# Who waits for the dispatches' scatters, and who writes their padding rows

**Profile.** One profiled execution on the slowest core, in us unless ns is written; L12 is line 12 of the kernel. 1 busy time (PEld: TensorE's weight loads), 2 busy tenths in 40 slices (PEclk: granted clock), 3 DMA queues, 4 the chain that ended last, 5 costly groups with the idle time before them and its releaser, 6 DMA issues. The chain is left out here.

```text
span 2150.9 us, 52256 instructions
## 1 busy us (share of the span) xinstructions
PE 1726.3 (80%) x16077; PEld 1197.8 (56%) x16077; DVE 1545.2 (72%) x4552; ACT 1421.2 (66%) x3231; POOL 1428.3 (66%) x1538
## 2 busy tenths in 40 slices
PE   6999999799999367777745878777874499999974
PEld 3555555587877245555532445444543377777753
DVE  5888888578887546666644888888875488888854
ACT  5777777488888345555504998888874377777750
POOL 4555656368888637767771588887877277776765
PEclk9999999699999679999956999999886699999985
DMA  5100000311111346666561111211101677777738
GB/s 114 28 0 0 0 0 1 84 62 45 46 45 47 88 138 192 176 171 178 151 243 30 38 60 59 88 59 48 54 30 40 179 235 228 227 231 228 231 115 357
DMA packets 169841, 233.73 MB, mean 109 GB/s; under 512 B 60032, under 2 KB 131957, under 8 KB 162190
## 3 DMA queue, kind: packets, MB, share of 16 engines
q1 hardware_dynamic: 142446, 172.32, 27.2%
q0 software_dynamic: 26880, 52.27, 7.3%
q10 hardware_dynamic: 288, 6.42, 0.7%
HBM read 155.37 MB, written 79.23 MB: 109 GB/s over the span
## 5 line engine op out<-in xcount | busy, mean ns | idle before, releaser
L2596 POOL DMA_INDIRECT expert_out<-moe_yr,moe_to x448 | 496.7, 1109 | 263.0 <-DVE moe_yr L2575 139.0
L1149 POOL DMA_INDIRECT expert_rows<-d_row,d_pos x392 | 384.0, 979 | 106.3 <-issue 89.8
L2511 ACT ACTIVATE moe_ah<-moe_hps,moe_w 128x512 f32<-128x512 f32 (+1 forms) x336 | 230.2, 685 | 208.3 <-PE moe_hps L2461 204.7
L2552 DVE TENSOR_TENSOR moe_hl<-moe_ah,moe_hh 128x512 fp32r<-128x512 f32 (+1 forms) x336 | 235.6, 701 | 100.2 <-ACT moe_hh L2516 94.4
L1369 PE MATMUL scales_ptps<-ident,scales_pr 113*128 113x113 f32 x512 | 99.5, 296 | 100.5 <-DVE scales_sc L1477 50.0
L550 POOL TENSOR_TENSOR window_pr<-window_pr,window_rc 113x392 f32<-113x392 f32 x128 | 108.9, 851 | 106.9 <-DVE window_rc L494 106.8
L2459 PE MATMUL moe_hps<-moe_xh,moe_w 128*128 128x512 f32 (+1 forms) x336 | 138.3, 412 | 35.6 <-DMA moe_w<-moe_split 31.1
L2471 PE MATMUL moe_yps<-moe_hh,moe_w 128*128 128x512 f32 (+1 forms) x336 | 145.0, 432 | 0.9 <-DVE moe_hl L2552 0.9
L1369 PEld LDWEIGHTS scales_ptps<-ident,scales_pr 113*128 113x128 f32 x512 | 60.8, 150 | 150.6 <-POOL scales_pr L1608 64.2
L2447 PE MATMUL moe_xps<-ident,moe_xb 128*128 128x128 f32 x448 | 73.5, 289 | 87.7 <-DMA moe_xb<-expert_rows 87.4
L538 POOL TENSOR_TENSOR window_sc<-window_sc,window_mx 113x392 f32<-113x392 f32 x128 | 107.8, 842 | 49.8 <-DVE window_mx L468 48.8
(11 more groups left out here) (283 smaller groups left out, 5052.8 us busy)
## 6 DMA issues: line engine op xcount, KB each, us to landing
moe_w<-moe_split SPq DMA_DIRECT2D x56, 1026.5 KB, 5.3
moe_xb<-expert_rows SPq DMA_DIRECT2D x112, 264.0 KB, 3.1
moe_w<-moe_split SPq DMA_DIRECT2D x56, 449.5 KB, 3.6
c_yy<-expert_out SPq DMA_DIRECT2D x28, 448.0 KB, 6.4
final_yy<-expert_out SPq DMA_DIRECT2D x28, 448.0 KB, 6.2
expert_out<-moe_yr,moe_to POOLq DMA_INDIRECT x448
X<-in_x SPq DMA_DIRECT2D x32, 196.0 KB, 2.9
expert_rows<-d_row,d_pos POOLq DMA_INDIRECT x392
```

The costliest lines, as they stand in the source:

```text
L1149: pool.indirect_dma_start(out=self.rows_dram, out_offset=bass.IndirectOffsetOnAxis(ap=self.pos[j][:, i, k:k + 1], axis=0), in_=self.row[j] ...
L2511: act.activation(ah[n % NH][0:P, :], hps[n % 3][0:P, :], func, bias=bias(b, k)[0:P]).then_inc(h_done, 1)
L2552: dve.tensor_tensor(hl[n % NH][0:P, :], ah[n % NH][0:P, :], hh[n % NH][0:P, :].bitcast(F32), ALU.subtract).then_inc(hl_done, 1)
L2596: pool.indirect_dma_start(out=y_dram, out_offset=bass.IndirectOffsetOnAxis(ap=to[j][:, t:t + 1], axis=0), in_=yr[j][:, t, :], in_offset=No ...
```

**Starting point.**

| | before |
|---|---|
| time, median of 3 runs | 2145.22 us (2144.96 to 2152.33) |
| profiled execution's own time | 2152.71 us |
| its span | 2150.9 us |
| granted TensorE clock, mean of the span | 0.907 |
| busy PE / VectorE / ScalarE / GpSimd | 1726.3 / 1545.2 / 1421.2 / 1428.3 us |
| scatters of the two dispatches (L1149) | 392, 384.0 us busy on GpSimd |
| padding stores (L860, L864) | 18 of 264.0 KB, median 4.1 us to landing |

**Reference program.**

```python
t = _to_tokens(conv_attention_layers(x))                      # layers 0 and 1: (256, 49, 128)
t = t + _L2_attn_ref(_ln_t(t))
t = t + _L2_ffn_ref(_ln_t(t), ...)                            # 8 experts, hidden 192
t = t + _L3_attn_ref(_ln_t(t), ...)                           # three scales
t = t + _L3_ffn_ref(_ln_t(t), ...)                            # 8 experts, hidden 512

def _moe_forward(x, Wr, br, W1, b1, W2, b2):                  # the second mixture; the first is alike
    logits = xf @ Wr.T + br
    sel_w, sel_idx = jax.lax.top_k(jax.nn.softmax(logits, axis=-1), 2)
    sel_w = sel_w / jnp.sum(sel_w, axis=-1, keepdims=True)
    combine = jnp.zeros((N, E)).at[jnp.arange(N)[:, None], sel_idx].add(sel_w)
    h = jax.nn.gelu(jnp.einsum('nd,edf->enf', xf, W1) + b1[:, None, :])
    y = jnp.einsum('enf,efd->end', h, W2) + b2[:, None, :]
    return jnp.einsum('ne,end->nd', combine, y)
```

**Patch.** The padding rows of an expert are written with four neighbouring rows from each partition (2,112 bytes in one run) in place of four rows 128 apart (528 bytes each). All padding rows are alike, so the table holds the same. SyncE issues those of experts 0 to 3, ScalarE at the end of its program those of experts 4 to 7. `all_sent`, the wait for the landing of the scatters, goes from the end of GpSimd's program to the end of SyncE's. GpSimd's program then ends with its last scatter. Both dispatches are changed alike.

```diff
--- before.py
+++ after.py
@@ -854,14 +854,19 @@
                 sp.dma_start(wsplit[x - 1, :, 0:e.half], self.wh[(x - 1) % 2][:, :].bitcast(F32)).then_inc(self.w_stored[(x - 1) % 2], 16)
                 sp.dma_start(wsplit[x - 1, :, e.half:2 * e.half], self.wl[(x - 1) % 2][:, :]).then_inc(self.w_stored[(x - 1) % 2], 16)
 
+    def pad_rows(self, eng, experts):
+
+        eng.wait_ge(self.tab, 2)
+        for x in experts:
+            n = eng.value_load(self.offs[0:1, x:x + 1], min_val=0, max_val=EXPERTS * REGION - BLOCK)
+            eng.dma_start(self.rows_dram[bass.ds(n, BLOCK)].rearrange("(p t) c -> p (t c)", p=C),
+                          self.pad[:, :, :].rearrange("p t c -> p (t c)")).then_inc(self.padded, 16)
+
     def pads(self, sp):
         sp.wait_ge(self.loaded, 16 * 8)
-        spare = self.rows_dram[EXPERTS * REGION:EXPERTS * REGION + BLOCK].rearrange("(t p) c -> p t c", p=C)
-        sp.dma_start(spare, self.pad[:, :, :]).then_inc(self.padded, 16)
-        sp.wait_ge(self.tab, 2)
-        for x in range(EXPERTS):
-            n = sp.value_load(self.offs[0:1, x:x + 1], min_val=0, max_val=EXPERTS * REGION - BLOCK)
-            sp.dma_start(self.rows_dram[bass.ds(n, BLOCK)].rearrange("(t p) c -> p t c", p=C), self.pad[:, :, :]).then_inc(self.padded, 16)
+        spare = self.rows_dram[EXPERTS * REGION:EXPERTS * REGION + BLOCK].rearrange("(p t) c -> p (t c)", p=C)
+        sp.dma_start(spare, self.pad[:, :, :].rearrange("p t c -> p (t c)")).then_inc(self.padded, 16)
+        self.pad_rows(sp, range(0, EXPERTS // 2))
         for j in range(2):
             sp.wait_ge(self.w_stored[j], 32 * EXPERTS // 2)
         sp.wait_ge(self.b_stored, 16)
@@ -1251,6 +1256,7 @@
         def _(sp):
             d.weights(sp)
             d.pads(sp)
+            d.all_sent(sp)
 
         def pair(s, p, ahead):
 
@@ -1624,7 +1630,6 @@
                         d.scatter(pool, c, (p,))
 
             steps(body)
-            d.all_sent(pool)
 
         @block.scalar
         def _(act):
@@ -1777,6 +1782,7 @@
                             d.split_high(act, s.g // 3 - 1)
 
             steps(body)
+            d.pad_rows(act, range(EXPERTS // 2, EXPERTS))
 
 
 def after(eng, semaphore, count):
```

**Predicted.** GpSimd's drain was taken to bound the two seams between dispatch and expert blocks; 2145.2 - 7.9 gave about 2137 us, forecast as 2138 us, range 2129 to 2147.

**After the run.** New time over old: 0.9963, so close to no change.

| | before | after |
|---|---|---|
| time, median of 20 runs each | 2147.4 us | 2138.42 us |
| range of the runs | 2141.68 to 2152.69 us | 2133.26 to 2144.1 us |
| span of the profiled execution | 2150.9 us | 2133.0 us |
| granted TensorE clock, mean of the span | 0.907 | 0.918 |

The ratio of the times is 0.9963, with a 95% interval of 0.9953 to 0.9972: 0.37% faster, 7.9 us of 2147.4, between 6.0 and 10.1 us. (The two medians lie 9.0 us apart; the ratio is what the comparison goes by.)

What follows compares the result with a forecast made beforehand.

Steps and rivals of the forecast that it cites:

- forecast sum: At the two dispatch ends: seams end 4.0 and 3.9 us earlier; 2145.2 - 7.9, about 2137 us.
- the doubtful step: At both dispatch ends: GpSimd's drain costs the same from its start, 7.73 and 8.23 us, once it skips the landings.
- The prediction allowed for 0.7 us: At both seams: the drain shrinks to 0.7 us, SyncE ends the seams, about 14 us go: 2131 us.
- the prediction's way to no gain at all: At both seams: the drain's end is tied to the last scatter, 12.0 and 12.3 us after it: 2145 us.
- the padding's halved issue and longer runs earn nothing: At both seams: SyncE's padding, done even before at 1680.6 and 751.6 us, is off the path; gains nothing itself.
- the feared turn: At both seams: drain with landings outstanding and scatters slowed by two-queue padding stretch each by some 2 us: 2150 us.
- the drain begin 0.2 us after the last scatter: At both dispatch ends: GpSimd's drain begins about 0.2 us after the last scatter, ending near 1682.8 and 754.1 us.

**Why the prediction was right.**

**The main cause.** At the end of each dispatch every engine stands still until GpSimd's drain is over, and that drain takes 8.2 us in the first dispatch and 7.7 in the second, counted from the point at which GpSimd's program has nothing else ahead of it. Before, GpSimd first waited some 4.1 us for its last scatters to land and then drained; the two added up. With the wait on SyncE they run side by side, and the seam from the last scatter to the first load of the expert blocks shrank from 14.23 to 10.19 us and from 13.87 to 9.64 us, 8.27 us in all. With the wait moved alone and the padding left as it was, the seams were 10.20 and 9.63 us and the kernel took 2136.4 us, beside 2144.93 for the kernel before (ratio 0.996, interval 0.9941 to 0.9979): the whole gain is the wait's.

**The forecast sum held.** The prediction took 4.0 and 3.9 us off the two seams, 7.9 us in all. The seams lost 4.23 us (second dispatch) and 4.04 us (first), 8.27 in all; the runs' ratio of 0.9963 is 7.9 us, between 6.0 and 10.1. That the figures agree as closely as they do, 7.9 with 7.9 and 2138 with 2138.42 us, is partly chance: the runs don't tell 7.9 from 8.3, and the sum started from 2145.2 us, the median of three runs, where twenty gave 2147.4. The prediction took the drain for a cost that starts with its turn, not one that hangs on a landing. That was the doubtful step, and the two traces alone didn't settle it, since the drain also ended about 6.2 us after the last landing in both. With the old padding and the moved wait the drain ended only 2.9 us after the last landing seen and still 7.8 us after the last scatter, which settles it.

**The drain didn't shrink.** The prediction allowed for 0.7 us, the length behind the expert blocks' scatters, which would have let SyncE end the seams, and put some 14 us on it; by the times at which SyncE was done before (751.6 and 1680.6 us, with drains to 758.0 and 1686.8) it would have been 12.6. The drain kept its length in every kernel: 8228 and 7730 ns where a wait stands ahead of it, and where none does it ends 7.8 to 8.4 us behind the last scatter. Nor is that end tied to the last scatter at the 12.0 and 12.3 us of before, the prediction's way to no gain at all.

**One step was put too simply: that the padding's halved issue and longer runs earn nothing because they are off the path.** Beside the moved wait that is so: with and without them the seams agree to 0.01 us. In the kernel as it was it isn't. There the wait for the scatters' landing was on the path, and the padding lengthened it: with eight stores in runs of 528 bytes the stretch from the first padding to the last scatter of the first dispatch moved 229 GB/s, and the last scatters of the second dispatch were seen to land 4.1 us after the last one's record had ended. With the padding changed alone, to runs of 2,112 bytes from two queues, the stretch moved 333 GB/s, the last scatters landed after 1.6 us, and the seams lost 2.18 and 2.45 us. How much of that is the run length and how much the second queue isn't shown. The prediction looked for the padding's own landing, 1680.6 us and ahead of the drain's end, and missed what it did to the scatters' landing. It cost the forecast nothing, because the wait that the padding lengthened leaves the path when it is moved. For the same reason the feared turn, padding from two queues slowing the scatters by 2 us a seam, went the other way.

**The record of a drain has to be read by its end.** The prediction had the drain begin 0.2 us after the last scatter. In the changed kernel its record opens at 1655.9 us, 6.9 us before the last scatter is through, and lasts 14.6 us; that isn't a longer drain, since its end still comes 7.8 us after the scatter. The Trainium skill, in "Perfetto Trace Analysis", section "DMA Instruction — SWDGE (GPSIMD)", says that the end that the profile gives for such a DMA is the end of making descriptors, not of moving data. The traces agree: in the second dispatch the landing was seen 4.1 us after the record of the last scatter had ended in the kernel before, and 1.5 us after it in the changed one.

**What stays open** is why the drain takes 7.7 to 8.2 us at a dispatch's end and 0.70 behind the expert blocks, which also scatter. A wait ahead of it, the padding, a small operation behind the last scatter and a bound on the scatters' rows made no difference. Behind the combination, where GpSimd runs tensor operations alone, the drain ended 0.1 us after the last of them (the operation at 1128.04 us, the drain at 1128.1); a dispatch has tensor operations and scatters, and whether the mix is what costs isn't shown. Fewer scatters, or a dispatch without GpSimd's other work, weren't tried.

**What to carry to other kernels.**

When a phase ends in a barrier, look at each engine's last wait and drain as a sum, and give a wait for a landing to an engine that has time to spare, so that it runs beside the longest drain and not ahead of it. Two remedies for the same wait don't add: here 8.3 us by moving it, 4.6 us by shortening it, 8.3 us by both. A trace that leaves two readings of a steady gap (behind which event does it start?) is settled by changing one of the events alone.

**What the runs showed of the hardware.**

GpSimd's drain at a dispatch's end lasted the same to the nanosecond in the kernel before and in the one with the padding changed alone (8228 and 7730 ns, with no packet moved by any DMA engine between 1681 and 1687 us in the kernel before), and ended 7.8 to 8.4 us behind the last scatter in the four others, so it behaves as a fixed cost of the phase. Behind the two phases of expert blocks it took 0.70 to 0.71 us in all six traces. At the barrier that follows the clearing of the semaphores, the kernel before drains once more at each of eight places: 34 to 40 ns on GpSimd, 7 to 19 ns on the other four. The Trainium skill, in "VectorE: DVE Perf Modes", section "The DRAIN you can't avoid", gives about 12 ns, constant on all five engines, for the drains of the preamble and postamble. No run here shows those by themselves; the drains measured here stand inside the program.

With padding stores of 528-byte runs from one queue, and the scatters beside them, the DMA engines moved 229 GB/s from the first padding store to the last scatter of the first dispatch; with runs of 2,112 bytes from two queues they moved 325 GB/s in the changed kernel and 333 in the one with the padding changed alone. Run length and queues weren't changed apart.
